# A decoder block on one core: the last four heads in units of two heads by eight batches, the second attention's first pairs placed inside the first attention's end, and row sums shared with POOL

## Chip, cores and metric

One core of a Trainium2 chip. The metric is device microseconds of one execution; the kernel before takes 301.29 us (median of 3 runs, 301.12 to 301.49). Engines: PE (TensorE), DVE (VectorE), ACT (ScalarE), POOL (GpSimd), SP (SyncE, which here only issues DMAs). Each engine runs its own instructions in the order in which they are written; semaphores order them across engines.

## What is computed

A post-norm decoder block on x of 16 batches x 56 tokens x 256 features, all in float32:

```python
x = layernorm(x + self_attention(x))        # 16 heads of 128, causal softmax, output projection
x = layernorm(x + cross_attention(x, ctx))  # 16 heads of 16, causal: 56 latent rows of ctx are used
x = layernorm(x + experts(x))               # relu(x W1 + b1) -> softmax over 8; sum_k alpha_k U_k V_k x
```

## The kernel before

**Numbers.** Each float32 operand of a large product is split into a rounded part and the remainder (`w_h`, `w_l`); a product is three matmuls (helper `three`, L957 to L963): high x high, low x high, high x low. The high parts are rounded by ACT (L431), the low ones subtracted by POOL (L347) or DVE (L658). Products land in eight PSUM banks, named `b_qk` (2), `b_st` (`b_s`, `b_t`), `b_z` (2) and `b_vo` (2).

**First attention.** The 16 heads go in four groups of four. A unit (index `s`) is one head with all 16 batches. PE's order in a unit (L1095 to L1120): q and k of the unit (`qk`, 24 matmuls of 448 columns, evacuated by ACT at L445), transposes of the previous unit's normalised probabilities (L1008), scores of this unit (L1024), P·V of the previous unit (L1041). With the first unit of a group also come the values of the group's four heads (`values`, L1046) and the output projection of the previous group (`project`, L1077). Around it: DVE masks, takes the maximum and subtracts (`center`, L683), ACT exponentiates (L455), DVE sums and inverts (L699), POOL normalises (L340), ACT and DVE evacuate z as high and low part (L458, L705). Groups 1 to 3 run in a loop on SP, POOL, ACT and DVE; PE's code is unrolled. In the loop SP issues each group's next 512 KB weight blocks into `raw` when the old ones have been split, and 14 small moves inside `v` (L289).

**Between the attentions** (L1160 to L1212): the last group's projection in pieces, added to x by DVE (L716); moments by DVE (`moments`, L765), rstd by POOL (`inverse_deviation`, L381), normalisation by ACT (L546) or DVE (L785); transposes of the normalised x (`transpose_x`), evacuated as high (ACT, L540) and low part (DVE, L793); queries of the second attention (`queries`, four of 448 columns); latent values (`latent_values`, four matmuls each, placed by ACT at L473). Output tiles are of 128 tokens, seven in all, taken as pairs 0-1, 2-3, 4-5 and the single 6.

**Second attention.** Eight pairs of batches. Per pair: mask and scores on PE (`scores2`, L1223 and L1229), maximum (L877) and subtraction (L884) on DVE, exponential on ACT (L602), row sums (L866, 896 columns) and reciprocal (L871) on DVE, normalisation on POOL (L406), eight transposes on PE (L1242), evacuation by ACT (L592), P·V on PE (L1257), z as high (ACT, L598) and low part (DVE, L891). PE's loop over `u` (L1324) writes scores of pair u, P·V of pair u-3, transposes of pair u-2:

```python
            for u in range(PAIRS):
                scores2(u)
...
                if u >= 3:
                    pv2(u - 3)
                if (j := out2_after(u - 4)) is not None:
                    out2(u - 4, j)
                if u >= 2:
                    transposes2(u - 2)
```

The scores share one pair of banks, so scores of pair u+1 wait for the subtraction of pair u. Then come, interleaved by hand (L1339 to L1388), the output product `out2`, the second LayerNorm, the hidden layer (`hidden`), the experts and the third LayerNorm.

## Time and profile before

| | |
|---|---|
| median of 3 runs | 301.29 us |
| the profiled execution | 300.72 us |
| its span, first to last instruction | 298.6 us |
| busy: PE, DVE, ACT, POOL | 278.1, 157.8, 150.6, 93.5 us |
| PE's granted clock, mean | 0.996 |

The profile tells for each engine when an instruction ran and what ended the idle time before it. Times inside it count from the span's start; the difference of 2.1 us between the profiled execution and its span lies outside the instructions. The chain of waits follows the last instruction back to what released it, step by step. A busy time of overlapping instructions on one engine is that of their union, and matmuls in a row overlap: the distance between their starts is shorter than the duration shown.

### The profile page before, as it was taken

How to read it: one execution, taken by the hardware profiler on the slowest of the kernel's cores; microseconds unless marked ns; L12 is line 12 of the kernel's file. 1: busy time of each engine (PE TensorE's matmuls, PEld its weight loads, DVE VectorE, ACT ScalarE, POOL GpSimd, SP SyncE). 2: the span in 40 equal slices, each digit the busy share in tenths (PEclk: the TensorE clock that was granted, in tenths of full speed). 3: DMA queues.
4: the chain of work that ended last, by engine and by line, in shares of the span. 5: the costliest groups of instructions: out<-in, count | busy, mean ns of one | idle time of the engine just before them, and what ended most of it. 6: DMA issues, size and time to landing. Idle time of an engine off the chain costs nothing.

```text
span 298.6 us, 8126 instructions
## 1 busy us (share of the span) xinstructions
PE 278.1 (93%) x3342; PEld 244.8 (82%) x3342; DVE 157.8 (53%) x326; ACT 150.6 (50%) x309; POOL 93.5 (31%) x118
## 2 busy tenths in 40 slices
PE   8899999999999999999999999999886697999982
PEld 4778899889999989999988999989854466898972
DVE  3767677502155540235551115556879998567665
ACT  3583677530477652067754026754446556634341
POOL 6214335500146410016631013661234434310111
PEclk9999999999999999999999999999999999999998
DMA  7983000540000351000061000020000000000021
GB/s 207 247 276 136 9 3 3 150 159 9 0 2 2 99 197 20 2 2 2 13 244 48 11 2 2 2 72 2 1 0 2 2 3 2 0 2 2 0 70 53
DMA packets 9327, 15.39 MB, mean 52 GB/s; under 512 B 3600, under 2 KB 6160, under 8 KB 9296
## 3 DMA queue, kind: packets, MB, share of 16 engines
q1 hardware_dynamic: 9152, 14.79, 15.7%
q8 instruction: 26, 0.43, 0.6%
q10 hardware_dynamic: 144, 0.13, 0.1%
q14 instruction: 5, 0.04, 0.0%
HBM read 13.08 MB, written 0.92 MB: 47 GB/s over the span
## 4 chain that ended last, share of the span: by engine, by line
PE 69%; DVE 11%; issue 6%; ACT 4%; POOL 4%; DMA 2%; SPq 2%; POOLq 0%; DVEq 0%; ACTq 0%
PE b_vo L962 27%; PE b_qk L962 21%; PE b_z L1041 4%; PE b_st L1024 4%; PE b_st L962 2%; PE b_z L962 2%; POOL w_l L347 2%; SPq L289 2%; PE b_st L1008 2%; DVE mx L877 2%; DVE raw L884 2%; DMA xraw<-xT 2%; DVE rs L866 1%; PE b_st L1242 1%; POOL raw L406 1%
## 5 line engine op out<-in xcount | busy, mean ns | idle before, releaser
L347 POOL TENSOR_TENSOR w_l<-raw,w_h 128x256 fp32r<-128x256 f32 (+1 forms) x50 | 45.6, 927 | 69.8 <-ACT w_h L431 62.0
L962 PE MATMUL b_qk<-xt_h,w_h 128*128 128x448 f32 x128 | 47.8, 373 | 0.9 <-DVE xt_l L793 0.9
L962 PE MATMUL b_qk<-xt_l,w_h 128*128 128x448 f32 x128 | 46.6, 364 | 0.0
L962 PE MATMUL b_qk<-xt_h,w_l 128*128 128x448 f32 x128 | 46.6, 364 | 0.0
L445 ACT COPY qT<-b_qk 128x448 f32<-128x448 f32 x32 | 17.0, 532 | 40.6 <-PE b_qk L962 39.6
L692 DVE TENSOR_TENSOR prob<-b_st,mask 120x448 f32<-120x448 f32 x16 | 10.0, 624 | 48.6 <-PE b_st L1024 48.6
L340 POOL TENSOR_TENSOR probn<-prob,rinv 120x448 f32<-120x448 f32 x16 | 15.1, 945 | 57.8 <-DVE rinv L703 57.8
L716 DVE TENSOR_TENSOR acc<-b_vo,acc 128x512 f32<-128x512 f32 (+1 forms) x16 | 10.0, 624 | 43.6 <-PE b_vo L962 43.6
L962 PE MATMUL b_vo<-w_h,z_h 128*128 128x256 f32 x112 | 31.7, 283 | 0.5 <-POOL w_l L347 0.5
L962 PE MATMUL b_vo<-w_l,z_h 128*128 128x256 f32 x112 | 31.4, 280 | 0.0
L962 PE MATMUL b_vo<-w_h,z_l 128*128 128x256 f32 x112 | 31.3, 280 | 0.0
L431 ACT CAST w_h<-raw 128x256 fp32r<-128x256 f32 (+1 forms) x58 | 27.5, 484 | 0.2 <-DMA raw<-weights 0.2
L962 PEld LDWEIGHTS b_qk<-xt_h,w_h 128*128 128x128 f32 x128 | 24.0, 188 | 3.8 <-issue 1.1
L962 PEld LDWEIGHTS b_qk<-xt_l,w_h 128*128 128x128 f32 x128 | 24.0, 188 | 1.7
L461 ACT CAST z_h<-b_z 128x448 fp32r<-128x448 f32 x32 | 15.5, 536 | 19.6 <-PE b_z L1041 19.6
L962 PEld LDWEIGHTS b_qk<-xt_h,w_l 128*128 128x128 f32 x128 | 24.1, 188 | 1.5
L513 ACT COPY v<-b_vo 128x512 f32<-128x512 f32 x28 | 16.4, 586 | 15.9 <-PE b_vo L962 15.5
L445 ACT COPY kT<-b_qk 128x448 f32<-128x448 f32 x32 | 17.1, 533 | 11.5 <-PE b_qk L962 11.1
L962 PE MATMUL b_vo<-w_h,xt_h 128*128 128x512 f32 x56 | 22.4, 400 | 0.5 <-ACT v L513 0.5
L385 POOL TENSOR_TENSOR rstd<-veps,neg_half 128x2 f32<-128x2 f32 (+1 forms) x12 | 7.9, 659 | 45.4 <-DVE veps L776 45.3
L962 PE MATMUL b_vo<-w_l,xt_h 128*128 128x512 f32 x56 | 21.9, 390 | 0.0
L962 PE MATMUL b_vo<-w_h,xt_l 128*128 128x512 f32 x56 | 21.8, 390 | 0.0
(161 smaller groups left out, 625.5 us busy)
## 6 DMA issues: line engine op xcount, KB each, us to landing
raw<-weights SPq DMA_DIRECT2D x18, 512.0 KB, 4.8
acc<-x SPq DMA_DIRECT2D x1, 896.0 KB, 5.5
v<-v SPq DMA_DIRECT2D x56, 16.0 KB
raw<-weights SPq DMA_DIRECT2D x2, 384.0 KB, 8.4
out<-acc SPq DMA_DIRECT2D x3, 256.0 KB, 2.1
ctx_raw<-ctxT SPq DMA_DIRECT2D x2, 238.0 KB, 8.5
xraw<-xT SPq DMA_DIRECT2D x2, 224.0 KB, 3.4
xraw<-xT SPq DMA_DIRECT2D x1, 448.0 KB, 5.4
```

The costliest lines, as they stand in the source:

```text
L340: pool.tensor_tensor(probn[0:ROWS, :, 0:S], prob[0:ROWS, :, 0:S], rinv[0:ROWS, :].unsqueeze(2).broadcast_to([ROWS, 8, S]), ALU.mult).then_ ...
L347: pool.tensor_tensor(cols(w_l), cols(raw), cols(w_h).bitcast(F32), ALU.subtract).then_inc(w_lo[m], 1)
L385: pool.tensor_tensor(rstd[:, t.start:t.stop], veps[:, t.start:t.stop], neg_half[:, 0:len(t)], ALU.pow).then_inc(rstd_ready, 1)
L431: act.copy(cols(w_h), cols(raw)).then_inc(w_hi[m], 1)
L445: act.copy(dst[:, (n // 2) * HALF:(n // 2 + 1) * HALF], b_qk[n % 2][:, 0:HALF]).then_inc(qk_evac, 1)
L461: act.copy(z_of(z_h, i, r), z_bank(r)).then_inc(z_hi, 1)
L513: act.copy(v[:, j, :], b_vo[(j + 1) % 2][:]).then_inc(v_evac, 1)
L692: dve.tensor_tensor(masked, scores, mask[0:ROWS, :, 0:S], ALU.add).then_inc(mask_done, 1)
L716: dve.tensor_tensor(a, b_vo[j % 2][:, 0:len(t) * D].rearrange("p (t d) -> p t d", d=D), a, ALU.add).then_inc(o_added, 1)
L962: last = pe.matmul(out_, a, b, start=(start and n == 0), stop=(stop and n == len(steps) - 1), **kw)
L1024: mm = pe.matmul(b_s[SLOT * r:SLOT * r + S, t * P + SLOT * c:t * P + SLOT * c + S], qT[:, cols], kT[:, cols], start=True, stop=True)
L1041: mm = pe.matmul(b_z[SLOT * c:SLOT * (c + 1), r, pair * S:(pair + 1) * S], v[rows, pair, e:e + SLOT], pT[rows, pair, 0:S], start=True, sto ...
```

## The change

- The last group (heads 12 to 15) is taken out of the loops. Its four units are each two heads by eight batches: units 0 and 1 do batches 0 to 7 of all four heads, units 2 and 3 batches 8 to 15. Matmul shapes stay as they were (`qk_unit`, `pv_unit`).
- The output projection of this group is cut by tiles 0-1, 2, 3-4, 5-6 (`part_tiles`). Tiles 0 to 2 (384 tokens, `LOW`) are projected before the last unit; their first LayerNorm, x transposes and queries come within the last unit; the scores of pairs 0, 1 and 2 of the second attention are placed among the last unit's P·V and the projection of tiles 3 to 6. The queries become two of 384 columns and two of 2 x 256.
- Latent values, x transposes and queries of the second half follow between those pairs; the loop over `u` is left for u = 4 to 7. Of the first LayerNorm, tiles 3 to 6 are normalised by ACT and tile 2 by DVE.
- W_q of the second attention gets SBUF of its own and is loaded at the start (256 KB, after `wv`) rather than as a 512 KB block at the end. W_out and W_1 (`K_`), V (`V_`) and U (`O_`) of the later stages are split in two halves each; U's low halves are written into POOL's queue between pairs 3, 4 and 5.
- POOL adds the two halves of each exponentiated row (`add_halves`, 120 x 448 outputs) into `part2`, and DVE's `sums2` reduces 448 columns instead of 896.
- PSUM banks change hands: scores of the second attention and the experts' `ranks` use `b_qk` (now one tensor `b_2`), x transposes use `b_vo`, the output product uses `b_z`.

```diff
+        p2 = [raw[:, i, :].rearrange("p (h m) -> p h m", m=SLOT) for i in (Q_, K_)] + [ctx_raw[:, 0:XH, :]]
+        part2 = flat(prob)[:, 0:XH * S // 2].rearrange("p (h m) -> p h m", m=S // 2)
...
+            sp.dma_start(wq_raw, weights[NG, Q_].rearrange("p (k n) -> p k n", k=KD)[:, :, 0:D]).then_inc(d_wq, 16)
...
+            with sp.Fori(1, NG) as g:
+                for m in (Q_, K_, V_):
+                    next_weights(m, g)
+                move_values(g)
+                next_weights(O_, g)
+            next_weights(K_, NG)
+            next_weights(V_, NG)
+            move_values(NG)
+            next_weights(O_, NG)
...
+            return (range(0, 2), range(2, 3), range(3, 5), range(5, 7))[j]
...
+            last = (NG - 1) * G
             for m in (Q_, K_):
-                split_lo(m, qk_cols(m, G - 1), (NG + 1) * G)
+                pool.wait_ge(qk_ready, last * 4)
+                split_lo(m, qk_cols(m, G - 1), NG * G)
+            norm(last)
+            pool.wait_ge(wq_hi, 1)
+            pool.tensor_tensor(wq_l[:], wq_raw, wq_h[:].bitcast(F32), ALU.subtract).then_inc(wq_lo, 1)
+            pool.wait_ge(w_lo[Q_], NG * G)
+            pool.memset(p2[0][:, :, S:SLOT], 0.0).then_inc(p2_zeroed, 1)
+            for h in range(2):
+                split_lo(O_, half(O_, h), (NG - 1) * 2 + h + 1)
+            norm(last + 1)
+            norm(last + 2)
...
+            norm(last + 3)
+            for h in range(2):
+                split_lo(K_, half(K_, h), NG * G + h + 1)
+            pool.wait_ge(w_lo[K_], NG * G + 2)
+            pool.memset(p2[1][:, :, S:SLOT], 0.0).then_inc(p2_zeroed, 1)
+            for h in range(2):
+                split_lo(V_, half(V_, h), NG * 2 + h + 1)
+            def add_halves(p):
+                pool.wait_ge(exp2_done, p + 1)
+                if p > 0:
+                    pool.wait_ge(sum2_done, p)
+                pool.tensor_tensor(part2[0:ROWS], p2[p % 3][0:ROWS, :, 0:S // 2], p2[p % 3][0:ROWS, :, S // 2:S],
+                                   ALU.add).then_inc(part2_done, 1)
+            add_halves(0)
             inverse_deviation(2)
             inverse_deviation(3)
                 pool.tensor_tensor(rows, rows, rinv2[0:ROWS, p % 2, :].unsqueeze(2).broadcast_to([ROWS, XH, S]),
                                    ALU.mult).then_inc(pn2_ready, 1)
-            split_lo(O_, half(O_, 0), NG * 2 + 1)
-            split_lo(O_, half(O_, 1), NG * 2 + 2)
...
             for p in range(PAIRS):
                 norm2(p)
+                if p + 1 < PAIRS:
+                    add_halves(p + 1)
+                if p in (3, 4):
+                    split_lo(O_, half(O_, p - 3), NG * 2 + p - 2)
...
+            act.wait_ge(s_ready, last + 3)
+            evac_qk(last + 3, 0)
+            evac_qk(last + 3, 1)
+            normalize(0)
+            evac_qk(last + 3, 2)
+            evac_qk(last + 3, 3)
+            evac_xT(0, x1_low)
+            evac_xT(1, x1_low)
+            evac_pT(last + 2)
+            evac_z_hi_unit(last + 2, 2)
+            exp(last + 3)
+            evac_q2(0)
+            evac_q2(1)
+            for h in range(2):
+                split_hi(K_, half(K_, h), w_landed(K_, NG))
+            evac_pT(last + 3)
+            for h in range(2):
+                split_hi(V_, half(V_, h), w_landed(V_, NG))
+            evac_z_hi_unit(last + 3, 3)
+            exp2(0)
+            place_values(0)
+            place_values(1)
+            exp2(1)
+            normalize(2)
+            place_values(2)
+            place_values(3)
+            evac_xT(2, x1)
+            normalize(3)
+            place_values(4)
+            evac_xT(3, x1)
+            evac_q2(2)
+            evac_pT2(0)
+            exp2(2)
+            evac_z2_hi(0)
+            evac_q2(3)
+            exp2(3)
+            act.wait_ge(o_ready, NG * 4)
+            for u in range(4, PAIRS):
+                evac_pT2(u - 3)
+                if u == 4:
+                    place_values(5)
+                evac_z2_hi(u - 3)
                 if u == PAIRS - 1:
                     normalize(4)
                     evac_pT2(5)
                 exp2(u)
+                if u < 6:
+                    place_values(u + 2)
+                    split_hi(O_, half(O_, u - 4), w_landed(O_, NG))
...
+            center(last + 2)
+            row_sums(last + 2)
+            evac_z_lo_unit(last + 1, 1)
...
+                add_o_step(LAST, j)
+                moments(0, j, (o_added, LAST * 4 + j + 1))
+            dve.wait_ge(o_added, LAST * 4)
+            evac_xT(0, x1_low)
+            evac_xT(1, x1_low)
+            center(last + 3)
+            evac_z_lo_unit(last + 2, 2)
+            row_sums(last + 3)
...
-                dve.wait_ge(exp2_done, p + 1)
-                dve.tensor_reduce(rs2[0:ROWS, p % 2, :], p2[p % 3][0:ROWS, :, 0:S], AX_X,
-                                  ALU.add).then_inc(sum2_done, 1)
+                dve.wait_ge(part2_done, p + 1)
+                dve.tensor_reduce(rs2[0:ROWS, p % 2, :], part2[0:ROWS], AX_X, ALU.add).then_inc(sum2_done, 1)
...
-                if u == 2:
-                    dve.wait_ge(w_lo[O_], 2 * NG + 2)
+                if u == 1:
+                    evac_z_lo_unit(last + 3, 3)
                 max2(u)
                 sub2(u)
+                if u == 1:
+                    first_norm(2)
+                    first_norm(3)
+                if u == 2:
+                    evac_xT(3, x1)
                 if u >= 3:
                     evac_z2_lo(u - 3)
                 if u >= 1:
                     sums2(u - 1)
                     recip2(u - 1)
+                if u == 1:
+                    evac_xT(2, x1)
                 if (j := out2_after(u - 4)) is not None:
                     second_sums(j)
...
+            def qk_unit(s, u):
+                batches = slice(u // 2 * NB // 2, (u // 2 + 1) * NB // 2)
+                for n in range(2):
+                    h = 2 * (u % 2) + n
+                    for m in (Q_, K_):
+                        wh, wl = qk_weights(m, h)
+                        pe.wait_ge(w_lo[m], LAST * G + h + 1)
+                        pe.wait_ge(qk_evac, s * 4 + 2 * n + m - 1)
+                        three(b_qk[m][:, 0:HALF],
+                              [((wh[:, k, :], wl[:, k, :]), (xt_h[:, k, batches, 0:S], xt_l[:, k, batches, 0:S]))
+                               for k in range(KD)]).then_inc(qk_ready, 1)
...
+            def pv_unit(s, u):
+
+                pe.wait_ge(pt_ready, s + 1)
+                pe.wait_ge(v_evac, NG * VT)
+                pe.wait_ge(z_hi, s * 2)
+                pe.wait_ge(z_lo, s * 2)
+                if u == 2:
+                    pe.wait_ge(v_moved, NG * 2 * VT * 16)
+                for slot, c, r in ((slot, c, r) for slot in range(PAIRS) for c in range(2) for r in range(2)):
+                    e = (2 * (u % 2) + slot // 4) * E + c * SLOT
+                    rows = slice(SLOT * r, SLOT * r + S)
+                    mm = pe.matmul(b_z[SLOT * c:SLOT * (c + 1), r, slot * S:(slot + 1) * S],
+                                   v[rows, 4 * (u // 2) + slot % 4, e:e + SLOT], pT[rows, slot, 0:S],
+                                   start=True, stop=True)
+                    if slot == PAIRS - 1 and c == 1:
+                        mm.then_inc(z_ready, 1)
+
...
+                pe.wait_ge(xT_lo, max(n + 1, 2))
+                if n < 2:
+                    pe.wait_ge(wq_lo, 1)
+                else:
+                    pe.wait_ge(values_placed, n + 2)
+                for g in range(GP) if n >= 2 else (n,):
+                    cols = slice(LOW + (n - 2) * 2 * P, LOW + (n - 1) * 2 * P)
+                    dst = b_qk[g][:, 0:LOW] if n < 2 else query_bank(n)[:, g * 2 * P:(g + 1) * 2 * P]
+                    xs = [t[:, :, cols] for t in x1] if n >= 2 else x1_low
+                    mm = three(dst, [(tuple(w[:, k, g * P:(g + 1) * P] for w in (wq_h, wq_l)),
+                                      tuple(x[:, k, :] for x in xs)) for k in range(KD)])
+                mm.then_inc(q2_ready, 1)
...
+            qk_unit(last + 1, 1)
+            transposes(last)
+            scores(last + 1)
+            pv_unit(last, 0)
+            qk_unit(last + 2, 2)
+            transposes(last + 1)
+            scores(last + 2)
+            pv_unit(last + 1, 1)
+            pe.wait_ge(w_lo[O_], 2 * NG)
+            pe.wait_ge(z_lo, (last + 1) * 2)
+            pe.wait_ge(o_added, LAST * 4)
+            for j in (0, 1):
+                project_heads(LAST, j, range(0, 2), last=False)
+            pe.wait_ge(z_lo, (last + 2) * 2)
+            for j in (0, 1):
+                project_heads(LAST, j, range(2, 4), first=False)
+            qk_unit(last + 3, 3)
+            transpose_x(0)
+            transpose_x(1)
+            transposes(last + 2)
+            scores(last + 3)
+            pv_unit(last + 2, 2)
+            queries(0)
+            queries(1)
+            pe.wait_ge(z_lo, (last + 3) * 2)
+            project_heads(LAST, 2, range(0, 2), last=False)
+            scores2(0)
+            transposes(last + 3)
+            project_heads(LAST, 3, range(0, 2), last=False)
+            pv_unit(last + 3, 3)
+            scores2(1)
+            latent_values(0)
+            latent_values(1)
+            pe.wait_ge(z_lo, (last + 4) * 2)
+            for j in (2, 3):
+                project_heads(LAST, j, range(2, 4), first=False)
+            scores2(2)
+            latent_values(2)
+            latent_values(3)
+            transpose_x(2)
+            latent_values(4)
+            transpose_x(3)
+            queries(2)
+            transposes2(0)
+            scores2(3)
+            pv2(0)
+            queries(3)
+            transposes2(1)
+            latent_values(5)
+            latent_values(6)
+            pe.wait_ge(w_lo[K_], NG * G + 2)
+            for u in range(4, PAIRS):
                 scores2(u)
-                if u < 2:
-                    queries(2 + u)
-                if u == 1:
-                    latent_values(5)
-                if u == 2:
-                    latent_values(6)
-                if u >= 3:
-                    pv2(u - 3)
+                pv2(u - 3)
+                if u == 4:
+                    latent_values(7)
                 if (j := out2_after(u - 4)) is not None:
                     out2(u - 4, j)
-                if u >= 2:
-                    transposes2(u - 2)
+                transposes2(u - 2)
```

## Rows read from the trace of the kernel before

**Rows 1.** Busy time by windows: PE, PEld, DVE, ACT, POOL, clock, DMA share, GB/s.
```profile
189.00:252.20 63.20, 52.90 (x778) 43.94 (x774) 48.42 (x91) 36.76 (x72) 25.67 (x28) 1.00 0.03 10
217.00:252.20 35.20, 26.37 (x452) 19.40 (x448) 31.02 (x46) 20.43 (x35) 14.94 (x12) 1.00 0.01 2
...
252.20:284.00 31.80, 31.01 (x280) 28.30 (x281) 20.92 (x64) 13.04 (x28) 5.60 (x10) 1.00 0.01 3
```

**Rows 2.** Chain of waits, two pairs of the second attention: start, us, what.
```profile
229.31 1.10 DVE mx L877
...
230.50 1.09 DVE raw L884
231.59 0.30 DVE z_l L891
231.89 1.00 DVE rs L866
...
232.92 0.27 DVE rinv L871
...
233.25 1.70 POOL raw L406
...
235.00 1.04 PE b_st L1242 x8
...
236.35 0.84 PE b_z L1229 x16
...
237.21 1.10 DVE mx L877
```

**Rows 3.** Chain of waits, one unit of the first attention and a projection.
```profile
147.22 5.00 PE b_qk L962 x24
152.22 0.41 PE b_st L1008 x4
152.64 0.97 PE b_st L1024 x32
153.61 1.08 PE b_z L1041 x64
...
196.96 3.08 PE b_vo L962 x24
```

**Rows 4.** DMA issues: operation, count, KB each, median us to landing.
```profile
raw<-weights SPq DMA_DIRECT2D x18, 512.0 KB, 4.8
```

**Rows 5.** Timeline of DVE, POOL and ACT, 191 to 209 us: start, us, instruction.
```profile
191.35 1.15 DVE L708 TENSOR_TENSOR z_l<-b_z,z_h 128x448 fp32r<-128x448 f32 x2
...
205.29 0.69 DVE L716 TENSOR_TENSOR acc<-b_vo,acc 128x512 f32<-128x512 f32 x1 [1.14 <-PE b_vo L962]
...
207.27 0.71 POOL L385 TENSOR_TENSOR rstd<-veps,neg_half 128x2 f32<-128x2 f32 x1 [5.97 <-DVE veps L776]
...
208.29 1.09 ACT L546 ACTIVATE acc<-acc,shift,rstd 128x256 f32<-128x256 f32 x2 [1.15 <-POOL shift L391]
```

**Rows 6.** Groups by form on POOL: count, busy us, mean ns, idle before.
```profile
L347 POOL TENSOR_TENSOR w_l<-raw,w_h 128x256 fp32r<-128x256 f32 x32 | 22.9, 731 | 64.5 <-ACT w_h L431 56.6 <-PE b_qk L962 7.9
L347 POOL TENSOR_TENSOR w_l<-raw,w_h 128x512 fp32r<-128x512 f32 x18 | 22.8, 1274 | 5.4 <-ACT w_h L431 5.4
L340 POOL TENSOR_TENSOR probn<-prob,rinv 120x448 f32<-120x448 f32 x16 | 15.1, 945 | 57.8 <-DVE rinv L703 57.8
L406 POOL TENSOR_TENSOR raw<-raw,rinv 120x896 f32<-120x896 f32 x8 | 13.5, 1690 | 19.8 <-DVE rinv L871 19.8
```

**Rows 7.** Groups by form on DVE, the first attention's row sums.
```profile
L701 DVE TENSOR_REDUCE rs<-prob 120x8 f32<-120x448 f32 x16 | 9.9, 620 | 10.8 <-ACT prob L455 10.8
```

**Rows 8.** Timeline of PE and ACT: scores of pair 0, a normalisation, the hidden layer.
```profile
216.87 0.38 PE L1223 MATMUL b_z<-mask,ident_b 64*64 64x448 bf16 x4
...
248.19 1.09 ACT L546 ACTIVATE acc<-acc,shift,rstd 128x256 f32<-128x256 f32 x2 [1.56 <-POOL shift L391]
...
252.22 0.39 PE L962 MATMUL b_vo<-z_h,w_h 128*128 128x256 f32 x1 [0.22 <-DVE z_l L793]
```

More of the change, by code:

```diff
@@ L27 @@
 HALF = N // 2
+LOW = 3 * P
+LAST = NG - 1
 XH, XE, XL = 16, 16, 64
@@ L112, in build @@
         wv_raw = av[:, 1, 0:D]
+        wq_raw = av[:, :, D:2 * D]
         def flat(t):
@@ L461, in evac_z_hi, with evac_z_hi_unit @@
                     act.copy(z_of(z_h, i, r), z_bank(r)).then_inc(z_hi, 1)
+            def evac_z_hi_unit(s, u):
+                for r in range(2):
+                    act.wait_ge(z_ready, s * 2 + r + 1)
+                    act.copy(z_of_unit(z_h, u, r), z_bank_unit(r)).then_inc(z_hi, 1)
             def place_values(n):
@@ L528, in _ @@
             group(0, first=True)
-            with act.Fori(1, NG) as g:
+            with act.Fori(1, NG - 1) as g:
                 group(g)
-            for m in (Q_, K_):
-                split_hi(m, qk_cols(m, G - 1), w_landed(m, NG))
-            evac_pT(NH - 1)
-            place_values(0)
-            evac_z_hi(NH - 1, G - 1)
+            last = (NG - 1) * G
+            act.wait_ge(s_ready, last)
+            for n in range(4):
+                evac_qk(last, n)
+                if n < 2:
+                    split_hi(n, qk_cols(n, G - 1), w_landed(n, NG - 1))
+            evac_pT(last - 1)
+            evac_z_hi(last - 1, G - 1)
+            exp(last)
+            for j in range(VT):
+                act.wait_ge(v_ready, (NG - 1) * VT + j + 1)
+                act.copy(v[:, j, :], b_vo[(j + 1) % 2][:]).then_inc(v_evac, 1)
+            act.wait_ge(s_ready, last + 1)
+            for n in range(4):
+                evac_qk(last + 1, n)
+                if n == 0:
+                    act.wait_ge(d_wq, 16)
+                    act.copy(wq_h[:], wq_raw).then_inc(wq_hi, 1)
+                if n == 2:
+                    act.wait_ge(o_ready, last)
+                    split_hi(O_, half(O_, 0), w_landed(O_, NG - 1))
+            evac_pT(last)
+            split_hi(O_, half(O_, 1), w_landed(O_, NG - 1))
+            evac_z_hi_unit(last, 0)
+            exp(last + 1)
+            act.wait_ge(s_ready, last + 2)
+            for n in range(4):
+                evac_qk(last + 2, n)
+            evac_pT(last + 1)
+            evac_z_hi_unit(last + 1, 1)
+            exp(last + 2)
             def evac_xT(n, dst):
-                t = o_tiles(n % 4)
+                t = tiles_of(n)
                 act.wait_ge(xT_ready, n + 1)
@@ L709, in evac_z_lo, with evac_z_lo_unit @@
                                       ALU.subtract).then_inc(z_lo, 1)
+            def evac_z_lo_unit(s, u):
+                for r in range(2):
+                    dve.wait_ge(z_hi, s * 2 + r + 1)
+                    dve.tensor_tensor(z_of_unit(z_l, u, r), z_bank_unit(r), z_of_unit(z_h, u, r).bitcast(F32),
+                                      ALU.subtract).then_inc(z_lo, 1)
             def add_o_step(g, j):
                 dve.wait_ge(o_ready, g * 4 + j + 1)
-                t = o_tiles(j)
+                t = o_tiles(j) if g is not LAST else part_tiles(j)
                 a = acc[:, t.start:t.stop, :]
@@ L760, in _ @@
             dve.wait_ge(d_x, 16)
-            with dve.Fori(1, NG) as g:
+            with dve.Fori(1, NG - 1) as g:
                 group(g)
-            evac_z_lo(NH - 1, G - 1)
+            last = LAST * G
+            center(last)
+            row_sums(last)
+            evac_z_lo(last - 1, G - 1)
+            add_o(LAST - 1)
+            center(last + 1)
+            row_sums(last + 1)
+            evac_z_lo_unit(last, 0)
+            center(last + 2)
+            row_sums(last + 2)
+            evac_z_lo_unit(last + 1, 1)
             def moments(layer, j, added):
                 sem_, count = added
-                tiles = o_tiles(j)
+                tiles = tiles_of(layer * 4 + j)
                 dve.wait_ge(sem_, count)
@@ L1319, in experts @@
                     mm.then_inc(u_ready, 1)
-            pe.wait_ge(w_lo[K_], (NG + 1) * G)
-            for u in range(PAIRS):
-                scores2(u)
-                if u < 2:
-                    queries(2 + u)
-                if u == 1:
-                    latent_values(5)
-                if u == 2:
-                    latent_values(6)
-                if u >= 3:
-                    pv2(u - 3)
+            last = LAST * G
+            qk_unit(last, 0)
+            transposes(last - 1)
@@ new lines, in _ @@
+            scores(last)
+            pv(last - 1, G - 1, LAST - 1)
+            values(LAST)
+            project(LAST - 1)
+            qk_unit(last + 1, 1)
[9 more added lines that the diff above has]
+            pe.wait_ge(o_added, LAST * 4)
```

210 lines of the change are left out of this document (73 added, 137 removed).

## The prediction

> **What bounds the kernel now.** I read the busy time by windows first. From 189.0 to 252.2 us (end of the first attention, first LayerNorm, second attention) PE is busy 52.9 of 63.2 us, so 10.3 us of PE idle lie there; 8.8 of them fall in 217.0 to 252.2, where DVE is the fullest engine (31.0 of 35.2) [rows 1]. Before 189.0 PE has no idle time to win. After 252.2 it is busy 31.0 of 31.8 us: whatever PE's arrival at 252.2 gains, the rest hands through to the end.
>
> Next the chain of waits in the second attention. It goes round in two pairs: maximum, subtraction, z_l, row sums, reciprocal on DVE, normalisation on POOL, transposes and scores of a later pair on PE, then the next maximum. From 229.31 to 237.21 that is 7.90 us, 3.95 per pair [rows 2]. Adding the pieces gives 7.84 with about 0.05 us for each handoff, so I use 0.05 for handoffs below.
>
> **The change part by part.** All times are on the clock of the profile of before. The PE prices are 5.00 for 24 matmuls of 448 columns, 0.41 for first-attention transposes, 0.97 for scores, 1.08 for P·V, and 3.08 for 24 matmuls of 256 columns, 0.12 each after the first [rows 3]. PE's columns do not change: the queries were 24 x 448 = 10752 and are 12 x 384 + 24 x 256 = 10752. So nothing is removed from PE; only idle time can be.
>
> *Loads and splits.* Wq (256 KB) is loaded at the start instead of a 512 KB block at the end; a 512 KB load lands in 4.8 us [rows 4], so half may hold the queue behind it 2.4 us at worst. Queued behind it are x, W_O and small vectors, none read for tens of us: I take 0, bounds 0 to +0.3. Its split replaces eight small ones on POOL and ACT in the last units, where both have slack: 0. The unrolled last group issues the same operations: 0.
>
> *Up to 189.0* each unit has the same matmuls in the same order: unchanged. Then PE gets 36 projection matmuls for tiles 0 to 2 (4.2 us) before the last unit. The first 18 end at 191.1; the second 18 need the z_l pair that starts at 191.35 and takes 1.15 [rows 5], so PE waits until 192.5. This is a **new wait of 1.4 us**, and all of the last unit is behind it. PE: 194.7.
>
> *Last unit.* Its q/k product ends at 199.6. Beside it runs the first LayerNorm of tiles 0 to 2: add at 205.29, rstd at 207.27, normalised 209.38, 4.1 us [rows 5]. It starts at 194.2 and would end at 198.3; ACT's normalisation stands behind two evacuations of q and k, so 198.95, still ahead of PE. Then on PE: x transposes 0.6 (one and a half times the 0.41), transposes 0.4, scores 1.0 (201.6), P·V after ACT's two x^T copies and p^T (202.9), two queries 2.2 (205.1), projection 1.4, **scores of pair 0 at 206.6** instead of 216.87 [rows 8], transposes 0.4, projection 1.4, P·V 1.1 (210.7), scores of pair 1 (211.8), two latent values of four 256-column matmuls each (212.9), projection 2.9 (215.7). A lead of 10 us, bought by putting other work behind it.
>
> *First LayerNorm of tiles 3 to 6.* DVE ends pair 1's subtraction at 214.6, only then adds and takes moments: rstd on POOL at 216.5 and 218.4, ACT's normalisations at 217.6 and 220.3 (the second queued behind two value placements and an x^T copy). PE waits at both transposes: 0.9, 0.4 and 1.6 us. DVE's row sums of pair 0 come at 218.3 and POOL normalises that pair at 219.4; then x^T low (221.2), pair 2's maximum and subtraction (223.3), x^T low, sums: pair 1 normalised on POOL at 224.9. PE then has queries, two transposes, P·V and two latent values in front of pair 4's scores, which start at 229.3.
>
> *Halves on POOL.* The price is not in the trace. The nearest row is a subtraction of two full operands: 0.731 for 256 and 1.274 for 512 columns, by interpolation 1.14 for 448. The lower end is the 448-column product with a broadcast operand, 0.945; the upper end the 896-column product, 1.69 [rows 6]. I take **1.14**, the row with two real operands. DVE's sum falls from 1.00-1.08 to that of 448 columns, 0.62 [rows 2, 7]. On POOL a pair now costs 1.69 + 1.14 = 2.83, and POOL goes round normalise, add, (DVE) sum and reciprocal 0.98 with handoff, normalise: 3.85 per pair against 3.95. The two splits of U, 1.27 each, now also stand here, between pairs 3 to 5; the DVE step hides all but 0.3 of each. Behind a late add queue the next normalisation and, for pair 5, the rstd of the second LayerNorm.
>
> The Trainium skill, "GPSIMD Engine Reference", section "4.1 Engine selection", speaks against this part: elementwise additions belong on VectorE, two-input ones being about twice as slow on GpSimd. By that ratio, an estimate is 1.24 us for the addition, twice DVE's 0.62, and the end would come about 0.3 us later.
>
> *Pairs.* Normalisations start at 224.9 (pair 1), 228.9, 233.9, 238.1 and 242.05 (pair 5). Pair 2's started at 233.25 [rows 2], a lead of 4.35. It shrinks: pair 4's scores wait on PE; ACT has an exponential, a value placement and a split, then p^T; POOL is full from 233.9 to 245.8: three normalisations, three additions, two splits, rstd and shift = 5.0 + 3.4 + 2.5 + 0.9 = 11.8. So ACT's normalisation in the second LayerNorm starts at 245.8 where it was 248.19 [rows 8], 2.4 earlier. Then p^T, the last exp and x^T on ACT, x^T low on DVE, as before: the hidden layer starts at 250.0 instead of 252.22 [rows 8]. **Sum: 2.2 us earlier.** Behind it only bank names change.
>
> The profiled execution took 300.72 us (span 298.6) and would take 298.5; it stands 0.57 below the median of 301.29, so the median goes to 299.1.
>
> The bounds: with 0.945 for an addition, 0.195 less on three in the full stretch gives 298.5; with 1.69 I walk the stretch again: pair 4 at 238.45, pair 5 at 243.0, the normalisation of ACT at 247.3, 300.6. Some 50 handoffs at 0.04 to 0.06 are another 0.5 either way.
>
> **The rivals.**
>
> *A: the lead survives.* If ACT and PE overlap better than in-order placing lets me see, POOL meets no full stretch and most of the lead of 4.35 at pair 2 stays: 301.29 - 4.1 = 297.2. For it: DVE's load per pair falls by about 0.45 us, and DVE was the fullest engine. Against it: POOL's 11.8 us of work stand in the way.
>
> *B: the lead is eaten.* Row sums now cost an addition plus a shorter sum, 1.14 + 0.62, in place of 1.08; if the addition starts only when DVE is already waiting for it, 0.7 per pair is lost, over pairs 4 to 6 2.1 us: 301.2, no change. For it: POOL runs in order and takes the next addition only after a 1.69 normalisation. Against it: by my times the exponential is done before POOL is free, so the addition lies ahead of DVE's turn. This is what the page's rule would do here.
>
> *C: slower, by ACT in front of PE.* In pairs 5 and 6 PE's P·V waits for ACT's p^T, which stands behind an exponential, a placement and a split. I have PE idle there 1.9 and 1.35 us, in the shadow of POOL. It decides once the P·V is so late that PE reaches the transposes after POOL is done, with DVE out of scores: I have 0.7 and 1.9 us of that already. If both waits count in full, 2.2 - 3.25: 1.05 later, 302.3. Against it: two pairs of scores stand ahead on DVE.
>
> *That it does nothing* would need the scores of pair 0 to run no earlier; the waits written into the program allow it, so I count this under B.
>
> **How the numbers follow.** About 0.2%, 0.6 us, is what a measurement of this kernel can tell from no change. Forecast 299.1, own range 298.0 to 300.6: 0.54. A 0.14, B 0.15, C 0.17. Faster takes the forecast and A: 0.68; same is B, 0.15; slower is C, 0.17. The range for 8 in 10 reaches from A's 297.2 to 302.0, past B and short of C's full price.
>
> **What would show it.** Right: a PE wait of about 1.4 us near 191 ending on z_l; the first second-attention scores near 206.6; POOL's addition at 1.1 to 1.2 us and DVE's sum at 0.62; POOL full between about 234 and 246; the hidden layer near 250.0; from there to the end the same length as before. Wrong: PE at those transposes waiting for ACT rather than POOL (C), DVE waiting on POOL's addition in each pair (B), a start-up longer than before, or an addition near 1.7.

## The result, and the profile after

The changed kernel takes 302.58 us (median of 13 runs, 301.74 to 304.39) where the kernel before takes 301.18 (median of 13 beside them, 300.64 to 301.94): ratio 1.0044, 95% interval 1.0027 to 1.0061. It is **slower by 1.4 us**; 299.1 was forecast. Run again with other kernels (e8 below) it gave 1.0051 (1.0027 to 1.0075).

| | before | after |
|---|---|---|
| profiled execution, span | 300.72, 298.6 us | 302.91, 301.2 us |
| busy PE, DVE, ACT, POOL | 278.1, 157.8, 150.6, 93.5 us | 280.9, 152.4, 151.5, 100.7 us |
| PE's granted clock, mean | 0.996 | 0.986 |

PE has no more columns to work through than before, yet it is busy 2.8 us longer, and its mean clock is lower. That is the first thing to follow. Busy time by windows of the changed kernel (columns as in [rows 1]; the clock stands third from the end):

```profile
217.00:254.41 37.41, 29.42 (x447) 23.22 (x445) 27.10 (x55) 23.70 (x43) 24.62 (x22) 0.92 0.01 2
254.41:286.00 31.59, 30.82 (x279) 28.11 (x276) 19.48 (x63) 13.02 (x28) 5.10 (x9) 0.99 0.01 2
...
235.00:240.00 5.00, 2.99 (x58) 2.36 (x59) 3.69 (x7) 3.99 (x7) 4.02 (x3) 0.83 0.00 0
240.00:245.00 5.00, 4.80 (x73) 3.58 (x72) 3.03 (x6) 3.00 (x7) 4.05 (x3) 0.83 0.01 3
245.00:250.00 5.00, 3.20 (x66) 2.12 (x63) 4.79 (x12) 2.24 (x4) 3.64 (x4) 1.00 0.00 0
250.00:255.00 5.00, 4.14 (x50) 3.81 (x51) 2.72 (x7) 3.23 (x6) 2.95 (x3) 0.69 0.01 3
```

In the second attention the clock was 1.00 before [rows 1]; now it is 0.92 over the stretch, by two falls to the lower of its levels (1.2 of 2.4 GHz). PE's timeline shows what stood ahead of each:

```profile
193.88 0.38 PE L1096 MATMUL b_vo<-w_h,z_h 128*128 128x256 f32 x1 [0.92 <-DVE z_l L830]
...
208.03 0.38 PE L1357 MATMUL b_qk<-mask,ident_b 64*64 64x448 bf16 x4
...
220.24 0.66 PE L1331 MATMUL b_vo<-ident,acc 128*128 128x128 f32 x4 [0.87 <-ACT acc L640]
...
223.38 0.66 PE L1331 MATMUL b_vo<-ident,acc 128*128 128x128 f32 x4 [1.64 <-ACT acc L640]
...
233.44 0.98 PE L1373 MATMUL b_st<-ident,ctx_raw 120*120 120x120 f32 x8
...
238.09 0.85 PE L1390 MATMUL b_vo<-v 120*32 120x56 f32 x32 [2.01 <-ACT v L674]
238.87 1.86 PE L1373 MATMUL b_st<-ident,raw 120*120 120x120 f32 x8
240.65 0.59 PE L1357 MATMUL b_qk<-mask,ident_b 64*64 64x448 bf16 x4
...
250.86 0.63 PE L1331 MATMUL b_vo<-ident,acc 128*128 128x128 f32 x4 [2.21 <-ACT acc L640]
...
252.09 0.41 PE L1096 MATMUL b_z<-w_h,z_h 128*128 128x256 f32 x1
252.30 0.41 PE L1096 MATMUL b_z<-w_h,z_l 128*128 128x256 f32 x1
...
254.41 0.58 PE L1096 MATMUL b_vo<-z_h,w_h 128*128 128x256 f32 x1
```

PE stands idle for 2.01 us ahead of pair 2's P·V, and the transposes right behind it take 1.86 us where eight of them took about 1.04 [rows 2]. It stands idle for 2.21 us ahead of the second LayerNorm's first transposes; a microsecond later matmuls of 256 columns start 0.21 us apart instead of 0.12 [rows 3]. The hidden layer starts at 254.41, 2.2 us later than before [rows 8]. Behind it the length is nearly the same: 46.8 us to the end of the span, 46.4 before.

What PE waited for between 189 and 290 us: in total, times, longest:

```profile
PE b_vo L1331 <- ACT acc L640: 4.7, 3, 2.2
PE b_vo L1390 <- ACT v L674: 2.2, 2, 2.0
PE b_vo L1096 <- DVE z_l L830: 0.9, 1, 0.9
...
PE b_st L1373 <- POOL ctx_raw L467: 0.4, 1, 0.4
```

PE waits for **ACT**, not for POOL. The three waits of the first line are those at 220.24, 223.38 and 250.86 us; the first two belong to the first LayerNorm and lowered no clock in this execution. ACT's timeline ahead of the first, and POOL's ahead of the second:

```profile
234.82 0.95 ACT L684 ACTIVATE raw<-raw 120x896 f32<-120x896 f32 x1 [1.48 <-DVE raw L1011]
235.68 0.73 ACT L539 COPY v<-b_z 56x256 f32<-56x256 f32 x2
236.43 0.62 ACT L492 CAST w_h<-raw 128x512 fp32r<-128x512 f32 x1
237.07 0.96 ACT L674 COPY v<-b_st 120x960 f32<-120x960 f32 x1
...
249.62 1.09 ACT L640 ACTIVATE acc<-acc,shift,rstd 128x256 f32<-128x256 f32 x2 [2.04 <-POOL shift L440]
```

```profile
245.87 1.69 POOL L467 TENSOR_TENSOR ctx_raw<-ctx_raw,rinv 120x896 f32<-120x896 f32 x1 [1.18 <-DVE rinv L996]
247.52 1.14 POOL L456 TENSOR_TENSOR prob<-raw 120x448 f32<-120x448 f32 x1
248.62 0.70 POOL L434 TENSOR_TENSOR rstd<-veps,neg_half 128x2 f32<-128x2 f32 x1
249.39 0.19 POOL L440 TENSOR_TENSOR shift<-nmean,rstd 128x2 f32<-128x2 f32 x1
```

The p^T that pair 2's P·V needs (237.07) is the fourth in ACT's queue, behind the exponential of pair 4, a value placement and a split of U. The transposes that it evacuates end at 234.42, while ACT still stands idle waiting for DVE's subtraction of pair 4. The normalisation of the second LayerNorm waits for a deviation that stands on POOL behind the addition of pair 6.

One thing has to be taken out of comparisons of single profiles: the start. The second part of x^T (448 KB) lands 6.6 us after its issue here, 5.4 before, and everything up to the last group is 1.4 us later (the first evacuation of its values on ACT, before and then after):

```profile
156.31 0.59 ACT L513 COPY v<-b_vo 128x512 f32<-128x512 f32 x1
...
157.68 0.59 ACT L608 COPY v<-b_vo 128x512 f32<-128x512 f32 x1
```

In the 14 profiles of this study the load of x^T took between 4.7 and 6.7 us, with the kernel before's program as with the change's. Times "from the same start" below have that offset subtracted.

### The profile page after: what moved, and what is told of

It reads as the page before. It is cut to its first block, busy times and chain, and to the rows that moved or that the text cites. A ratio compares the mean times of both kernels' runs of the same rounds, so it can differ in the third digit from the quotient of the medians.

```text
span 301.2 us, 8072 instructions
## 1 busy us (share of the span) xinstructions
PE 280.9 (93%) x3354; PEld 248.0 (82%) x3354; DVE 152.4 (51%) x324; ACT 151.5 (50%) x308; POOL 100.7 (33%) x122
## 4 chain that ended last, share of the span: by engine, by line
PE 72%; POOL 7%; DVE 6%; issue 4%; ACT 3%; DMA 3%; SPq 3%; POOLq 0%; DVEq 0%
PE b_qk L1096 26%; PE b_vo L1096 25%; PE b_st L1170 5%; PE b_z L1187 4%; PE b_st L1096 2%; SPq L315 2%; POOL raw L467 2%; DMA xraw<-xT 2%; PE b_st L1154 2%; POOL prob L456 2%; PE b_z L1203 1%; PE b_z L1096 1%; POOL ctx_raw L467 1%; PE b_vo L1429 1%; POOL w_l L385 1%
## 5 line engine op out<-in xcount | busy, mean ns | idle before, releaser
L385 POOL TENSOR_TENSOR w_l<-raw,w_h 128x256 fp32r<-128x256 f32 (+1 forms) x44 | 42.5, 981 | 49.2 <-ACT w_h L492 41.1
L1096 PE MATMUL b_qk<-xt_h,w_h 128*128 128x448 f32 x120 | 44.5, 371 | 0.0
L1096 PE MATMUL b_qk<-xt_l,w_h 128*128 128x448 f32 x120 | 43.7, 364 | 0.0
L1096 PE MATMUL b_qk<-xt_h,w_l 128*128 128x448 f32 x120 | 43.7, 364 | 0.0
L492 ACT CAST w_h<-raw 128x256 fp32r<-128x256 f32 (+1 forms) x52 | 25.4, 501 | 0.4 <-DMA raw<-weights 0.3
L1096 PEld LDWEIGHTS b_qk<-xt_h,w_h 128*128 128x128 f32 x120 | 22.5, 188 | 2.0
L1096 PEld LDWEIGHTS b_qk<-xt_l,w_h 128*128 128x128 f32 x120 | 22.5, 188 | 1.6
L1096 PEld LDWEIGHTS b_qk<-xt_h,w_l 128*128 128x128 f32 x120 | 22.5, 188 | 1.5
L1096 PEld LDWEIGHTS b_vo<-w_h,z_h 128*128 128x128 f32 x112 | 21.1, 188 | 1.3 <-DVE z_l L830 1.1
L1096 PEld LDWEIGHTS b_vo<-w_h,z_l 128*128 128x128 f32 x112 | 21.1, 188 | 0.1
```

The source lines that it names most:

```text
L385: pool.tensor_tensor(cols(w_l), cols(raw), cols(w_h).bitcast(F32), ALU.subtract).then_inc(w_lo[m], 1)
L492: act.copy(cols(w_h), cols(raw)).then_inc(w_hi[m], 1)
L1096: last = pe.matmul(out_, a, b, start=(start and n == 0), stop=(stop and n == len(steps) - 1), **kw)
```

## The experiments

Four theories were weighed. **T1**: PE's idle stretches lower its clock, and the work at half speed behind them eats the lead. **T2**: the idle stretches come from the order on ACT. **T3**: the second one comes from the addition ahead of the deviation on POOL. **R1**: POOL's additions set the pace of the loop. (R2, in the first expectation, is a clock that falls for another reason than idleness.) The kernel before stood at 301.15, 301.09 and 301.19 us in the three groups of runs.

**e1_fill.** Matmuls of 512 columns of zeros go into a free bank in two places where PE waits (`fill(n)` writes n of them).

```diff
                 scores2(u)
+                fill((0, 8, 3, 0)[u - 4])
                 pv2(u - 3)
...
+            fill(9)
             transpose_x(4)
```

> The changed kernel, with matmuls of zeros (512 columns, about 0.21 us each) put into the two places where TensorE stands idle longest: 8 ahead of the P·V of pair 2 (idle 2.01 us), 3 ahead of that of pair 3 (0.20 us), 9 ahead of the transposes of the second LayerNorm's first quarter (idle 2.21 us). Nothing else moves. T1 (the clock): the two idle stretches are what halves TensorE's clock after them, and the work at 0.50 costs the loop about 1.6 us behind the first and about 0.8 us net behind the second; with the idle time filled the clock stays at 1.00, the layer's hidden products start near 252.0 instead of 254.4, and the time is about 2.4 us under the changed kernel's 302.58: 300.2 (299.4 to 301.2). Rival R1 (POOL's additions set the pace of the loop, the clock is only a symptom): the loop is as long as before, 302.6, and filling brings nothing or costs up to 0.5 us. Rival R2 (the clock falls for another reason than idleness): the clock still falls to 0.50 near 238 and 252, time 302.6.

Measured: 300.95 us, ratio 0.9991 (0.9968 to 1.0014), 1.6 us under the changed kernel. That is inside T1's range, 0.75 above its 300.2. In its profile the clock is 1.00 from 215 to 285 us, and the hidden layer starts at 251.97, as expected (251.0 from the same start). Work was added and nothing was taken away, yet it is faster: R1's and R2's numbers are out.

**e2_late_u.** All four splits of U leave the loop.

```diff
-                if p in (3, 4):
-                    split_lo(O_, half(O_, p - 3), NG * 2 + p - 2)
...
+            for h in range(2):
+                split_lo(O_, half(O_, h), NG * 2 + h + 1)
...
                 if u < 6:
                     place_values(u + 2)
-                    split_hi(O_, half(O_, u - 4), w_landed(O_, NG))
...
             evac_xT(4, x2)
+            split_hi(O_, half(O_, 0), w_landed(O_, NG))
...
             normalize(5)
+            split_hi(O_, half(O_, 1), w_landed(O_, NG))
```

> The changed kernel with the four splits of the expert weights U taken out of the loop over the pairs: ScalarE's two (0.62 us each) moved behind the transposes' eviction and behind the second normalisation of the second LayerNorm, POOL's two (1.27 us each) moved behind the deviation of quarter 5. T2 (ScalarE's order): the P·V of pairs 2 and 3 waits for p^T behind exponentials, placement and split of U, so each of these evictions comes 0.62 us earlier; the idle stretch of 2.01 us falls to 1.4 us. If the clock then still halves, the gain is 0.6 to 0.9 us (301.7 to 302.0); if 1.4 us of idleness leaves the clock at 1.00, 1.5 us more (300.2 to 300.6). R1 (POOL's additions and splits set the loop's pace): POOL loses 2.5 us of work there and the loop is 1 to 2.5 us shorter, with POOL's waits unchanged in length. If U is hidden wholly, the time is 302.6.

Measured: 299.96 us, 0.9948 (0.9928 to 0.9968). That is more than the 0.62 us per eviction, and it fits the branch in which the clock falls less often: from 230 to 260 us the profile is at 1.00. R1's 1 to 2.5 us fits about as well; e11 tells the two apart. Of the waits for p^T the first is 1.37 instead of 2.01 us, but the second is 1.03 instead of 0.20, so their sum has not fallen. This execution shows a third place where the clock falls, ahead of 223 us, where PE waited 0.86 and 1.64 us for the first LayerNorm's normalisations:

```profile
222.52 1.12 PE L1333 MATMUL b_vo<-ident,acc 128*128 128x128 f32 x4 [1.64 <-ACT acc L641]
...
220.00:225.00 5.00, 3.25 (x17) 3.00 (x17) 3.45 (x5) 3.62 (x9) 2.81 (x3) 0.64 0.00 0
225.00:230.00 5.00, 5.00 (x69) 4.00 (x69) 1.54 (x3) 2.69 (x4) 1.96 (x2) 0.67 0.00 0
...
235.00:240.00 5.00, 3.12 (x66) 2.36 (x65) 4.49 (x7) 2.76 (x6) 2.81 (x3) 1.00 0.00 0
240.00:245.00 5.00, 3.97 (x73) 3.17 (x72) 4.35 (x8) 3.83 (x7) 3.28 (x3) 1.00 0.01 3
```

**e3_dve_sums.** `add_halves` is left out and `sums2` reduces all 896 columns after `exp2_done`.

> The changed kernel without POOL's addition of the halves: VectorE sums the whole rows of the exponentials, as the kernel before did. R1 (the additions are what ate the lead): 1.5 to 3.5 us faster than the changed kernel, 299.1 to 301.1. T1 (the clock after idle stretches): the additions give VectorE back about 0.5 us per pair and cost POOL 1.14 us, which on this path nearly cancel; ahead of the deviation of quarter 4 the addition of pair 6 stands on POOL for 1.1 us, which goes away. So between 1.0 us faster and 1.0 us slower than the changed kernel: 301.6 to 303.6, and idle stretches of about 2 us with a clock of 0.50 behind them remain.

Measured: 301.21 us, 1.0002 (0.9979 to 1.0025): 1.4 us under the changed kernel and between the two forecasts, 0.1 above R1's numbers and 0.4 below T1's. Neither held, and this run alone cannot tell them apart; e4, e9 and e10 bear on it.

**e4_before_adds.** The kernel before, with POOL's addition and VectorE's shorter sum alone.

```diff
+            add_halves(0)
             for p in range(PAIRS):
                 norm2(p)
+                if p + 1 < PAIRS:
+                    add_halves(p + 1)
```

> The kernel before with only the last part of the change: POOL adds the halves of each row of exponentials (1.14 us) and VectorE sums 448 columns instead of 896. R1 (the additions cost): slower than the kernel before by 1 us or more (302.2 and up). T1: they neither give nor cost much by themselves, within 0.6 us of the kernel before (300.6 to 301.8). Its first 15 us are those of the kernel before: the second part of x^T is expected to land at 7.6 us, not at the 8.8 us of the changed kernel, if the 1.2 us of its start-up are the change's.

Measured: 301.00 us, 0.9995 (0.9975 to 1.0015). An addition takes 1.146 us and costs nothing by itself in the kernel before; R1's 302.2 is out there. The second expectation failed, and usefully: with the kernel before's start, x^T took 6.7 us to land, and PE's clock fell at once:

```profile
10.00:15.00 5.00, 5.00 (x42) 4.08 (x44) 2.57 (x5) 2.93 (x7) 0.63 (x1) 0.66 0.50 106
```

So a late start also comes without the change. The next two runs ask the same with the load of W_q moved, beside the changed kernel itself.

**e7_wq_late** and **e8_after.**

```diff
-            sp.dma_start(wq_raw, ...).then_inc(d_wq, 16)
...
             sp.dma_start(b2_s[:], b2).then_inc(d_small, 16)
+            sp.dma_start(wq_raw, ...).then_inc(d_wq, 16)
```

> The changed kernel with the load of W_q of the second attention moved behind the last load of the start-up, instead of ahead of x's. If that load is what made the changed kernel's start 1.2 us later (its second part of x^T landed at 8.8 us against 7.6), that goes: second part at 7.6 us, 301.3 (300.8 to 301.9). If the start varies from execution to execution whatever the order (the kernel before with the additions alone, which loads nothing new, landed later still), the time is the changed kernel's: 302.5 (302.0 to 303.0).

> The changed kernel itself once more, as the yardstick of this chip: 302.6 (301.9 to 303.2) where the kernel before takes 301.2. In its profile T1 expects an idle stretch of about 2 us ahead of the P·V of pair 2 or ahead of the transposes, or of 1.6 us ahead of the first LayerNorm's last transposes, and a clock of 0.50 right behind at least one of them; the first 10 us may be those of either profile, if the start varies by itself.

Measured: e7 302.58 us, 1.0045 (1.0019 to 1.0071); e8 302.45 us, 1.0051 (1.0027 to 1.0075), over 300.64 to 304.64. The load of W_q costs nothing that these runs show. In e8's profile the clock falls twice again, but the two places are not the same two:

```profile
221.94 0.67 PE L1331 MATMUL b_vo<-ident,acc 128*128 128x128 f32 x4 [1.64 <-ACT acc L640]
...
250.46 0.63 PE L1331 MATMUL b_vo<-ident,acc 128*128 128x128 f32 x4 [2.20 <-ACT acc L640]
...
220.00:225.00 5.00, 3.36 (x20) 3.15 (x19) 4.00 (x6) 3.06 (x7) 2.22 (x2) 0.74 0.00 0
235.00:240.00 5.00, 2.95 (x64) 2.15 (x68) 3.91 (x7) 4.22 (x8) 3.92 (x3) 0.95 0.00 0
240.00:245.00 5.00, 4.51 (x68) 3.24 (x65) 3.32 (x6) 3.30 (x7) 4.16 (x4) 0.71 0.01 3
250.00:255.00 5.00, 4.32 (x62) 4.07 (x63) 2.71 (x7) 2.83 (x5) 3.36 (x3) 1.00 0.02 3
```

It fell near 223 and 240 us and not behind 250, though the idle stretch of 2.20 us was there too. Which of the three places lowers the clock differs between executions of one program. That at least one does in every execution is not shown place by place; the mean clock points to it: 0.979 to 0.987 in all 25 executions of the changed kernel, 0.990 to 1.000 in the 70 of the kernel before that ran beside the experiments.

**e5_late_swap_lat.** Late U as in e2; the deviation ahead of the addition on POOL; two latent values on PE each one pair later, into the waits.

```diff
                 norm2(p)
+                if p == 5:
+                    inverse_deviation(4)
                 if p + 1 < PAIRS:
                     add_halves(p + 1)
-                if p in (3, 4):
-                    split_lo(O_, half(O_, p - 3), NG * 2 + p - 2)
-                if p == 5:
-                    inverse_deviation(4)
...
-            latent_values(6)
...
                 scores2(u)
+                if u < 6:
+                    latent_values(u + 2)
                 pv2(u - 3)
-                if u == 4:
-                    latent_values(7)
```

> Three reorderings of the changed kernel together, no work added: the splits of U behind the loop (as in the run before this), the deviation of the second LayerNorm's first quarter ahead of the addition of pair 6 on POOL (it stands 1.1 us behind it), and the last two of TensorE's values of the second attention each one pair later, into the idle time ahead of the P·V of pairs 1 and 2. T1 and T2 (idle TensorE by the order on ScalarE and POOL, then the clock at 0.50): the idle stretch of 2.0 us ahead of pair 2's P·V falls under 1 us, that of 2.2 us ahead of the transposes to 1.2 us, neither halves the clock, and the layer's hidden products start 3 us earlier than in the changed kernel, counted from the same start: 299.0 (298.0 to 300.2). R1 (the additions set the pace): they are all still there, so no more than the 2.6 us that the late U alone gave: 300.0 or above.

Measured: 299.26 us, 0.9938 (0.9911 to 0.9966), with mean clocks from 0.989 to 1.000: inside the numbers of T1 and T2, under R1's 300.0. The two idle stretches are 0.71 and 0.94 us in its profile, with a clock of 1.00 behind them, though the fall ahead of 225 us still occurs in its profile (0.71 from 220 to 225). Its own fastest execution, 296.91, is one at a mean clock of 1.000.

**e6_all_fill.** e5 with zeros in the idle time that is left (3 and 6 ahead of the first LayerNorm's last transposes, 3 and 2 ahead of the P·V of pairs 2 and 3, 5 ahead of the second LayerNorm's first).

> The same three reorderings, and matmuls of zeros in the idle time that is left: 3 and 6 ahead of the transposes of the first LayerNorm's last two quarters (where the run with the late U showed a clock of 0.50), 3 and 2 ahead of the P·V of pairs 2 and 3, 5 ahead of the second LayerNorm's first transposes. T1 (the clock): clock 1.00 in every slice from 15 us to 285 us in the profiled execution, 0.5 us or more under the reorderings alone, 298.5 (297.5 to 299.7). If idleness was what cost, and not the clock, the zeros bring nothing: the time of the reorderings alone or up to 0.5 us more.

Measured: **298.24 us, 0.9910 (0.9893 to 0.9927)**, over 297.90 to 298.99. The clock is 1.00 throughout the second attention, and the transposes that took 1.86 us take 1.04:

```profile
236.91 1.04 PE L1375 MATMUL b_st<-ident,raw 120*120 120x120 f32 x8
...
240.05 0.60 PE L1392 MATMUL b_vo<-v 120*32 120x56 f32 x32 [0.48 <-ACT v L675]
...
249.44 0.39 PE L1098 MATMUL b_vo<-z_h,w_h 128*128 128x256 f32 x1 [0.29 <-DVE z_l L927]
```

This version beats both kernels: 2.9 us under the kernel before, 4.2 under the changed one.

**e9_all_fill_dve_sums.** e6 without POOL's additions (the edit of e3).

> The version with the three reorderings and the zeros, but VectorE sums whole rows (896 columns) and POOL adds nothing. With the clock held and no addition ahead of the deviation, the two prices of the change's third part stand bare: VectorE pays about 0.5 us more per pair, POOL 1.14 us less. T (the addition is worth nothing by itself): within 0.7 us of the 298.2 of that version: 297.5 to 298.9. R1 (the additions cost the loop): 297.2 or less. If the additions do give VectorE room: 299.0 or more.

Measured: 298.32 us, 0.9894 (0.9876 to 0.9913): the same as e6. The change's third part, POOL adding the halves, is worth nothing in this order with the clock held.

**e10_swap.** The deviation ahead of the addition, as in e5's diff, alone; the splits of U stay where the change has them.

> The changed kernel with one line moved: POOL computes the deviation of the second LayerNorm's first quarter ahead of the addition of pair 6. T3: the 1.4 us that the sums on VectorE gave came from this place: the normalisation ends 1.0 us earlier, the idle stretch ahead of the transposes falls from 2.2 to 1.2 us; 301.4 (300.7 to 302.1). If what the sums on VectorE gave came from the additions inside the loop: 302.5.

Measured: 301.81 us, 1.0025 (1.0002 to 1.0047): 0.7 us under the changed kernel, inside T3's numbers. The wait ahead of the second LayerNorm's first transposes falls from 2.21 to 1.02 us, as T3 has it; the 1.6 below is the first LayerNorm's. The other stretch of 2.0 us, and a clock of 0.66 from 240 to 245 us behind it, remain:

```profile
249.85 0.63 PE L1331 MATMUL b_vo<-ident,acc 128*128 128x128 f32 x4 [1.02 <-ACT acc L640]
...
PE b_vo L1331 <- ACT acc L640: 3.5, 3, 1.6
PE b_vo L1390 <- ACT v L674: 2.6, 2, 2.0
```

Of e3's 1.4 us this explains about half. The rest is within the two intervals, so whether the additions cost something inside the loop, in the changed kernel's own order, stays open.

**e11_late_u_pool.** Only POOL's two splits of U leave the loop; ACT's stay.

> The changed kernel with POOL's two splits of U (1.27 us each) behind the loop, ScalarE's two left where the change has them. T2 (it is ScalarE's order that made TensorE idle): POOL's splits lie in its idle time, so the changed kernel's time: 302.5 (301.9 to 303.1), idle stretch of 2.0 us ahead of pair 2's P·V as before. R1 (POOL sets the pace): it gets most of what the late U gave: 300.0 to 300.8.

Measured: 302.47 us, 1.0041 (1.0025 to 1.0057): nothing. No run moved ACT's two splits alone; by subtraction e2 and this run leave them, 1.2 us of work in front of two evictions, as what e2 won by moving.

**e12_after_all_fill.** The changed kernel with zeros in all three places, nothing moved. To e1's two places comes this one; the added wait keeps the zeros out of a bank that ACT still reads.

```diff
+            pe.wait_ge(values_placed, 2)
+            fill(3, b_s)
             transpose_x(2)
             latent_values(4)
+            fill(6, b_s)
             transpose_x(3)
```

> The changed kernel with zeros in all the places where the clock was seen to fall: 3 and 6 ahead of the transposes of the first LayerNorm's last two quarters as well as those of the first run with zeros (8, 3 and 9). Nothing moved, no wait taken away: what it gains is the clock's alone. T1: clock 1.00 from 15 us to 285 us in the profiled execution and a mean of 0.99 or more in nearly every execution; 300.4 (299.6 to 301.2), and the executions lie closer together than the changed kernel's 4.0 us. If the clock's fall ahead of 230 us is absorbed by waits that follow, it equals the first run with zeros, 300.9.

Measured: 300.16 us, 0.9955 (0.9938 to 0.9973), over 299.57 to 300.71, mean clock 0.995 to 0.997 in each execution. The hidden layer starts at 252.28, which from the same start is 251.0. From 15 to 285 us:

```profile
15.00:285.00 270.00, 263.51 (x3257) 233.02 (x3259) 138.94 (x287) 140.71 (x287) 92.27 (x97) 1.00 0.13 42
```

This is the price of the clock by itself, as far as the zeros delay nothing: 302.5 - 300.2 = **2.3 us**. With the clock held the change as written is 1.0 us faster than the kernel before. The three reorderings are worth another 1.9 us on top (e6 against e12).

## Why the prediction was wrong

Step by step, times of the changed kernel from the same start (profile less 1.4 us), and in brackets those of e12 (less 1.3 us), in which the clock is held:

- *W_q's load at 0*: right (e7).
- *A new wait near 191 on z_l, 1.4 us*: there, at the right place, 0.9 us.
- *Scores of pair 0 at 206.6*: right to the tenth (208.03 less 1.4). So the rearranged end of the first attention did what the walk said, and "it does nothing" is out.
- *PE's waits of 0.9 and 1.6 us at the first LayerNorm's last transposes*: 0.87 and 1.64.
- *Addition 1.14, sum 0.62*: 1.14 to 1.15 and 0.61. The bounds of 0.945 and 1.69 were not needed. The Trainium skill, "GPSIMD Engine Reference", section "4.1 Engine selection", speaks of a factor of about two for two-input elementwise work; the 1.24 us estimated by it was 0.1 too high. It doubled VectorE's sum, not an addition, and no run here has the addition on VectorE, so the factor itself is not shown.
- *Normalisations of pairs 1 to 5 at 224.9, 228.9, 233.9, 238.1, 242.05*: 225.3, 229.5, 234.6, 239.2, 244.5 (e12: 225.1, 229.4, 234.4, 238.9, 243.0). A few tenths are lost per pair in any case; the jump at pair 5 is the clock's.
- *POOL full from 233.9 to 245.8*: right only with the clock held. In the changed kernel POOL waits 0.64 and 1.18 us for DVE's reciprocal ahead of the normalisations of pairs 4 and 5; the second is long because DVE waits 1.83 us for the scores that PE computes at the lower clock. In e12 the first is 0.41 us, the second is gone, and the stretch runs from 234.4 to 246.9, 0.6 us longer than the walk had it. There POOL does pace the second LayerNorm from pair 4 on, and ACT's order in front of PE paces what comes ahead of it.
- *ACT's normalisation at 245.8, hidden layer at 250.0*: 248.2 and 253.0 (e12: 246.9 and 251.0).
- *The tail behind the hidden layer unchanged*: 46.8 us against 46.4, right within 0.4.

The forecast missed by 3.5 us (299.1 against 302.6). **The step that failed** is the pricing of PE's work after the waits that the prediction itself listed: the prices came from rows at a clock of 1.00, and the text never asked whether the clock would stay there. It had an idle time of 1.9 us for pair 2 (2.01 came) and called it covered "in the shadow of POOL". The time of the wait was indeed mostly covered: in e12 PE does no useful work in it either. What was not covered is the slow stretch that follows. That is 2.3 of the 3.5 us, over the three places together; the other 1.2 are the walk's tenths per pair (1.0 us at the hidden layer in e12) and the tail.

Rival C gave nearly the right time, 302.3, and the right place, ACT's queue in front of p^T; e2 and e11 point to that place. The nearness of its number is luck: it has no clock in it. With the clock held both of its waits are there at about the size it gave, 2.0 and 1.5 us (zeros included), yet e12 takes 300.16 us and its hidden layer starts at 251.0, 1.2 us ahead of the kernel before. So they do not count in full. PE's timeline of e12, and a line of POOL's:

```profile
240.62 0.59 PE L1457 MATMUL b_vo<-still 128*128 128x512 bf16 x2 [0.16 <-issue]
242.00 0.60 PE L1390 MATMUL b_vo<-v 120*32 120x56 f32 x32 [0.79 <-ACT v L674]
...
240.16 1.69 POOL L467 TENSOR_TENSOR raw<-raw,rinv 120x896 f32<-120x896 f32 x1 [0.41 <-DVE rinv L996]
```

In the changed kernel's own profile the second wait was 0.20 us, because PE came to it late. B, the lead eaten by additions, is out in the kernel before (e4) and in e6's order (e9); in the changed kernel's own order e3 leaves up to 0.7 us for it beside the deviation's place. A's 297.2 was reached by no median; e6's order and zeros come to 298.2. The range ended at 302.0, short by 0.6 us; C's own price of 302.3 had been left outside it.

What stays open is which of the three idle places lowers the clock in a given execution; e7's profile has two waits on p^T of 3.5 us together and a clock of 1.00 behind them, but 0.58 from 220 to 225 us. No run here controls that.

## What to carry to other kernels

When a reordering leaves TensorE less evenly fed, price the work behind each new wait at both clock levels, not only the wait: here waits that were mostly hidden cost 2.3 us through the clock. Read the granted clock of the windows and the mean clock of every execution before looking at any engine's waits; then test with matmuls of zeros in the idle places, an edit that moves nothing else. An operation that nobody needs soon (a split for a later stage) does not go in an in-order queue ahead of one that TensorE waits for.

## What was not expected of the hardware

PE's clock fell to half behind idle stretches of 2.01 and 2.21 us, while the same program kept 1.00 behind one of 2.20 us in another execution (e8). At the third place the same two waits, 0.87 and 1.64 us, lowered the clock in some profiles and not in others. In the kernel before, the longest wait in this part was 1.24 us, and its clock stayed 1.00; in e4's profile waits of 1.50 and 1.75 us left it at 1.00 too.

```profile
230.44 0.60 PE L1257 MATMUL b_vo<-raw,v 120*32 120x56 f32 x32 [1.24 <-ACT raw L592]
```

The first loads vary by as much as the whole effect studied: 448 KB of x^T took 4.7 to 6.7 us to land, and in e4's profile the late landing was followed by a clock of 0.66 from 10 to 15 us, where the changed kernel kept 1.00 behind a landing of 6.6 us. Single executions of the kernel before spread over 299.75 to 302.57 us; only medians of many tell a change of 1 us.
